# A projection by Strassen-Winograd products: the sums on VectorE, the stores by quarter, and the attention's first queries and keys loaded and normalised inside it

## The edit

In the projection, VectorE takes over from GpSimd the sums of the left operands and the two differences of weights (`form_sums`, `part`); GpSimd keeps the normalisation alone. The first pair is written out by itself on every engine, with its products in the order 0, 3, 1, 2, 5, 4, 6, the weight block b21 loaded second, and the second pair's transposes after products 4 and 6. In the opening iteration of a pass, VectorE adds the third result (`c12`, which lets the second bank be written again) ahead of the splits of operands 2 to 5, and the differences of weights are formed a pair earlier; from then on the order differs as the diff shows. Results are stored in quarters of 256 KB, each once it is clipped. During the third pass the first queries and keys are loaded, after the pair with q == 1, to the place where the attention has them, and normalised there; the attention's block signals the semaphores of those steps instead, and issues its small loads first. The low parts of the second half of the output weights are formed at the very end of the projection.

```diff
-    R_ORDER = (0, 2, 1, 3, 4, 5, 6)
+
+    FIRST = (0, 3, 1, 2, 5, 4, 6)
+    LATER = (0, 2, 1, 3, 4, 5, 6)
     C11, CLIP11, C22, CLIP22, C12, CLIP12, CLIP21 = range(1, 8)
     U1, V, U2, U3 = range(1, 5)
 
     def formed(p, j):
-        return 7 * p + R_ORDER.index(j) + 1
+        return 7 * p + (LATER if p else FIRST).index(j) + 1
+
+    def nth(it, j):
+
+        return 7 * it + (j if it else FIRST.index(j)) + 1
+
+    def differed(p, j):
+
+        return 4 * p + ({4: 1, 2: 2, 1: 3, 6: 4} if p else {1: 1, 4: 2, 2: 3, 6: 4})[j]
...
     def row(t):
+        if t >= NB:
+            return first_qk[:, t - NB, :]
...
             weights(0, 0, 0, b11, "b11")
+            weights(0, 1, 0, b21, "b21")
             weights(0, 0, 1, b12, "top")
             weights(0, 1, 1, b22, "top")
-            weights(0, 1, 0, b21, "b21")
...
                 if it >= 0:
                     if q == 1:
                         sp.wait_ge(s["r_lo"], 7 * p)
-                        sp.wait_ge(s["t14_done"], 2 * p)
+                        sp.wait_ge(s["t_done"], 4 * p)
                         weights(p, 0, 1, b12, "top")
+                        if p == PASSES:
+                            for i in range(2):
+                                sp.wait_ge(stored[i], (PAIRS + 1) * 16)
+                            sp.dma_start(first_qk[:, :, :], qkv[0, :, 0:2 * D].rearrange("p (a d) -> p a d", a=2)).then_inc(
+                                x_in[1], 16)
...
-                    for i in range(2):
-                        sp.wait_ge(s["combined"], 7 * it + (CLIP12, CLIP21)[i])
-                        sp.dma_start(qkv[2 * q + i, :, (p - 1) * D:p * D].rearrange("p (a n) -> p a n", a=2),
-                                     res[:, 2 * i:2 * i + 2, :]).then_inc(stored[i], 16)
-            for i in range(2):
-                sp.wait_ge(stored[i], ALL * 16)
+                    for i, clipped in ((0, CLIP11), (3, CLIP22), (1, CLIP12), (2, CLIP21)):
+                        sp.wait_ge(s["combined"], 7 * it + clipped)
+                        sp.dma_start(qkv[2 * q + i // 2, :, (p - 1) * D + i % 2 * N:(p - 1) * D + (i % 2 + 1) * N],
+                                     res[:, i, :]).then_inc(stored[min(i, 2)], 16)
+            for i in range(3):
+                sp.wait_ge(stored[i], ALL * (32 if i == 2 else 16))
...
-            def part(p, j, one):
-
-                weights_ready(pool, p, 2)
-                weights_ready(pool, p, 5 if j == 1 else 3)
-                if p:
-                    pool.wait_ge(s["mm_done"], 7 * (PAIRS * p - 1) + j + 1)
-                nc.gpsimd.tensor_tensor(r_raw[j][:, :, :], one[:, :, :], t2[:, :, :], ALU.subtract).then_inc(
-                    s["t14_done"], 1)
-
-            def add(n, i, to, one, other, op):
-                if n:
-                    pool.wait_ge(s["l_lo"], 7 * (n - 1) + (2, 3, 5, 6)[i])
-                nc.gpsimd.tensor_tensor(to, one, other, op).then_inc(s["summed"], 1)
-
-            normalise(0)
-            normalise(1)
-            for it in range(-1, ALL - 1):
-                n = it + 1
-                if (p := first_of(it)) is not None:
-                    part(p, 6, b21)
-                if (p := opens(it)) is not None:
-                    part(p, 1, b22)
-                left_ready(pool, n, 0)
-                add(n, 0, s1, a21, a22, ALU.add)
-                pool.wait_ge(s["summed"], 4 * n + 1)
-                add(n, 1, s2, s1, a11, ALU.subtract)
-                add(n, 2, s3, a11, a21, ALU.subtract)
-                pool.wait_ge(s["summed"], 4 * n + 2)
-                add(n, 3, s4, a12, s2, ALU.subtract)
-                if it + 2 < PAIRS:
-                    normalise(2 * it + 4)
-                    normalise(2 * it + 5)
+            for t in range(NB + 2):
+                normalise(t)
...
             def snap(it, which, bank, to, product_of):
-                act.wait_ge(s["mm_done"], 7 * it + product_of + 1)
-                if which in (U1, U2):
-                    act.wait_ge(stored[0], 16 * it) if it else None
-                elif which == U3:
-                    act.wait_ge(stored[1], 16 * it) if it else None
+                act.wait_ge(s["mm_done"], nth(it, product_of))
+                if it and which == V:
+                    act.wait_ge(s["combined"], 7 * (it - 1) + C22)
+                elif it and which == U3:
+                    act.wait_ge(stored[2], 32 * it)
                 elif it:
-                    act.wait_ge(s["combined"], 7 * (it - 1) + C22)
+                    act.wait_ge(stored[0 if which == U1 else 1], 16 * it)
                 nc.scalar.activation(to, bank, ACT.Copy).then_inc(s["snapped"], 1)
...
-            for it in range(-1, ALL):
-                n, run, go_on = it + 1, it >= 0, it + 1 < ALL
+            right_high(0, 0)
+            raw(0)
+            raw(1)
+            left_high(0, 0)
+            right_high(0, 3)
+            left_high(0, 3)
+            right_high(0, 1)
+            left_high(0, 1)
+            left_high(0, 2)
+            right_high(0, 2)
+            right_high(0, 5)
+            left_high(0, 5)
+            snap(0, U1, chain[0], res[:, 0, :], 0)
+            snap(0, V, bank_b, res[:, 4, :], 1)
+            snap(0, U2, chain[0], res[:, 1, :], 2)
+            right_high(0, 4)
+            left_high(0, 4)
+            left_high(0, 6)
+            right_high(0, 6)
+            snap(0, U3, chain[0], res[:, 3, :], 4)
+            raw(2)
+            raw(3)
+            for j in range(6):
+                left_high(1, j)
+            for it in range(1, ALL):
+                n, go_on = it + 1, it + 1 < ALL
                 first, opened = first_of(it), opens(it)
-                if run:
-                    left_high(it, 6)
-                    snap(it, U1, chain[it % 2], res[:, 0, :], 0)
+                left_high(it, 6)
...
             def differences(p):
 
                 dve.wait_ge(w_in["top"], 32 * (p + 1))
+                if not p:
+                    dve.wait_ge(s["t_done"], differed(0, 1))
                 nc.vector.tensor_tensor(b12[:, :, :], b22[:, :, :], b12[:, :, :], ALU.subtract).then_inc(s["t_done"], 1)
+                if not p:
+                    sum_for(0)
+
+            def sum_for(p):
                 dve.wait_ge(w_in["b11"], 16 * (p + 1))
-                dve.wait_ge(s["t_done"], 2 * p + 1)
+                dve.wait_ge(s["t_done"], differed(p, 4))
                 nc.vector.tensor_tensor(t2[:, :, :], b12[:, :, :], b11[:, :, :], ALU.add).then_inc(s["t_done"], 1)
+
+            def part(p, j):
+
+                if p:
+                    dve.wait_ge(s["mm_done"], 7 * (PAIRS * p - 1) + j + 1)
+                if p or j == 6:
+                    dve.wait_ge(s["t_done"], differed(p, 2))
+                    one, other = (b22 if j == 1 else b21), t2
+                else:
+                    one, other = b12, b11
+                if j == 6:
+                    dve.wait_ge(w_in["b21"], 16 * (p + 1))
+                else:
+                    dve.wait_ge(w_in["top"], 32 * (p + 1))
+                    dve.wait_ge(w_in["b11"], 16 * (p + 1))
+                nc.vector.tensor_tensor(r_raw[j][:, :, :], one[:, :, :], other[:, :, :], ALU.subtract).then_inc(
+                    s["t_done"], 1)
+
+            def add(n, i, to, one, other, op):
+                if n:
+                    dve.wait_ge(s["l_lo"], nth(n - 1, (1, 2, 4, 5)[i]))
+                nc.vector.tensor_tensor(to, one, other, op).then_inc(s["summed"], 1)
+
+            def form_sums(n):
+                left_ready(dve, n, 0)
+                add(n, 0, s1, a21, a22, ALU.add)
+                dve.wait_ge(s["summed"], 4 * n + 1)
+                add(n, 1, s2, s1, a11, ALU.subtract)
+                add(n, 2, s3, a11, a21, ALU.subtract)
+                dve.wait_ge(s["summed"], 4 * n + 2)
+                add(n, 3, s4, a12, s2, ALU.subtract)
 
             def combine(it, which, to, one, other):
                 nc.vector.tensor_tensor(to, one, other, ALU.add).then_inc(s["combined"], 1)
                 dve.wait_ge(s["combined"], 7 * it + which)
                 nc.vector.tensor_scalar(to, to, CLIP, -CLIP, ALU.min, ALU.max).then_inc(s["combined"], 1)
 
+            def c11(it):
+                dve.wait_ge(s["mm_done"], nth(it, 3))
+                dve.wait_ge(s["snapped"], 4 * it + U1)
+                combine(it, C11, res[:, 0, :], res[:, 0, :], bank_c)
+
+            def c22(it):
+                dve.wait_ge(s["snapped"], 4 * it + U3)
+                combine(it, C22, res[:, 3, :], res[:, 3, :], res[:, 4, :])
+
+            def c12(it):
+                dve.wait_ge(s["mm_done"], nth(it, 5))
+                combine(it, C12, res[:, 1, :], res[:, 1, :], bank_b)
+
+            def c21(it):
+                dve.wait_ge(s["mm_done"], 7 * it + 7)
+                if it:
+                    dve.wait_ge(stored[2], 32 * it)
+                nc.vector.tensor_scalar(res[:, 2, :], chain[it % 2], CLIP, -CLIP, ALU.min, ALU.max).then_inc(
```

(179 more changed lines are left out.)

27 lines of the change are left out of this document (2 added, 25 removed).

## The computation

```python
def _L0_attn_ref(hidden_states, Wqkv, q_ln_w, q_ln_b, k_ln_w, k_ln_b, Wout):
    B, S, _ = hidden_states.shape                       # 4 x 512 rows of 1024 in all: 16 blocks of 128
    qkv = jnp.einsum('bsd,ed->bse', hidden_states, Wqkv)
    qkv = jnp.clip(qkv, -CLIP_QKV, CLIP_QKV)
    q, k, v = jnp.split(qkv, [D_MODEL, 2 * D_MODEL], axis=-1)
    q = _layer_norm(q, q_ln_w, q_ln_b)
    k = _layer_norm(k, k_ln_w, k_ln_b)
    ...

def reference(x, ctx_4096, ...):
    x = x + _L0_attn_ref(_layernorm(x, axis=-1), L0_attn_Wqkv, ...)
    x = x + _L0_xattn_ref(_layernorm(x, axis=-1), ctx_4096, ctx_4096, ...)
    x = x + _L0_ffn_ref(_layernorm(x, axis=-1), ...)
    return x
```

## Baseline

| | us |
|---|---|
| time, median of 3 (lowest to highest) | 3135.51 (3135.17 to 3135.81) |
| the profiled execution's own time | 3136.8 |
| its span in the profile | 3135.0 |
| PE (TensorE) busy | 2898.9 (92%) |
| DVE (VectorE) busy | 2136.4 (68%) |
| ACT (ScalarE) busy | 1426.4 (45%) |
| POOL (GpSimd) busy | 1393.6 (44%) |
| TensorE's mean granted clock, of full speed | 0.974 |

### Its profile

How to read it: one execution, slowest core, us unless ns; L and a number is a source line. 1 busy time by engine, 2 the same in 40 slices (tenths; PEclk the granted TensorE clock), 3 DMA queues, 4 the chain that set the end, 5 groups by cost and what they waited for, 6 DMA issues and landing times. The chain is left out here.

```text
span 3135.0 us, 41256 instructions
## 1 busy us (share of the span) xinstructions
PE 2898.9 (92%) x14168; PEld 2203.8 (70%) x14168; DVE 2136.4 (68%) x3318; ACT 1426.4 (45%) x3203; POOL 1393.6 (44%) x1133
## 2 busy tenths in 40 slices
PE   5989989599999999999999779999999999799999
PEld 4768878366666666666666468888778888687787
DVE  6676665566666666666666676776766667688887
ACT  4343433456666666666666343333433333233332
POOL 5443432233333443333333434444243333778885
PEclk8999999899999999999999889999999999899999
DMA  3424332111111111111111213333522233733323
GB/s 141 181 108 155 115 148 108 68 48 48 47 47 47 47 47 59 48 47 47 54 47 47 104 61 126 115 114 114 175 88 88 88 115 108 226 104 107 106 81 128
DMA packets 100096, 293.75 MB, mean 94 GB/s; under 512 B 11649, under 2 KB 17793, under 8 KB 95361
## 3 DMA queue, kind: packets, MB, share of 16 engines
q1 hardware_dynamic: 99968, 292.09, 27.7%
HBM read 206.07 MB, written 85.98 MB: 93 GB/s over the span
## 5 line engine op out<-in xcount | busy, mean ns | idle before, releaser
L2070 PE MATMUL ff_room<-xy,ring 128*128 128x512 f32 x1860 | 445.3, 391 | 7.9 <-PEq L1134 7.9
L2070 PEld LDWEIGHTS ff_room<-xy,ring 128*128 128x128 f32 x1860 | 350.8, 189 | 81.2 <-issue 8.2
L2070 PE MATMUL ff_room<-xz,ring 128*128 128x512 f32 x1512 | 366.9, 392 | 12.8 <-ACT ends L1787 7.3
L2137 PE MATMUL ff_room<-w_hi,ring 128*128 128x512 f32 x1232 | 342.5, 395 | 23.2 <-DVE acc L1961 18.4
L2070 PEld LDWEIGHTS ff_room<-xz,ring 128*128 128x128 f32 x1512 | 286.0, 189 | 73.9 <-DVE ring L1471 9.7
L2137 PEld LDWEIGHTS ff_room<-w_hi,ring 128*128 128x128 f32 x1232 | 232.6, 190 | 77.8 <-issue 15.1
L1961 DVE TENSOR_TENSOR acc<-ff_room,acc 128x512 f32<-128x512 f32 x336 | 219.3, 685 | 64.6 <-PE ff_room L2137 63.9
L927 ACT ACTIVATE scores<-scores,neg_max 128x128 f32<-128x128 f32 x512 | 199.0, 390 | 106.8 <-DVE neg_max L708 104.9
L1787 ACT ACTIVATE ends<-ff_room 128x512 f32<-128x512 f32 x126 | 75.3, 598 | 378.2 <-PE ff_room L2070 378.2
L978 POOL TENSOR_TENSOR scores<-scores,row_rec 128x512 f32<-128x512 f32 x128 | 133.1, 1039 | 255.9 <-DVE row_rec L1050 255.9
L1907 DVE TENSOR_TENSOR ends<-ends,ff_room 128x512 f32<-128x512 f32 x168 | 115.2, 686 | 180.5 <-ACT ends L1787 167.3
(11 more groups left out here) (217 smaller groups left out, 6597.0 us busy)
## 6 DMA issues: line engine op xcount, KB each, us to landing
words<-in_w SPq DMA_DIRECT2D x86, 512.0 KB, 5.1
qkv<-qres SPq DMA_DIRECT2D x48, 512.0 KB, 2.7
hid<-ends SPq DMA_DIRECT2D x88, 256.0 KB, 3.3
hraw<-hid SPq DMA_DIRECT2D x20, 1024.0 KB, 5.2
qw<-in_w_attn SPq DMA_DIRECT2D x16, 1024.0 KB, 7.9
qx_raw<-xt SPq DMA_DIRECT2D x16, 1024.0 KB, 5.6
qk_in<-qkv SPq DMA_DIRECT2D x16, 1024.0 KB, 4.9
words<-in_w SPq DMA_DIRECT2D x88, 128.0 KB, 2.9
```

Of the source, the lines that this page charges most:

```text
L2070: last = nc.tensor.matmul(out.rearrange("p (a b) -> p a b", a=SETS), l, r, start=not onto and n == 0, stop=n == len(pairs) - 1, skip_group ...
L2137: last = nc.tensor.matmul(bank2(m, j, pair), l, r, start=onto is None and n == 0, stop=n == len(pairs) - 1, skip_group_check=onto is not None)
```

## On the chip

New time over old: 0.9886, so faster.

The changed kernel takes 3100.05 us (median of 4, 3097.94 to 3102.14) against 3135.66 us of the kernel before timed beside it: ratio 0.9886, 95% interval 0.9868 to 0.9903, so about 36 us less. The profiled executions span 3095.8 and 3135.0 us.

The account below looks back on a forecast made before the run. The prediction took TensorE as the limit in the first 590 us, with only its idle stretches to win. Gains of 12 + 20 + 3 = 35 us gave 3100 us, range 3086 to 3117.

Parts of the forecast that it names:

- the hand-over to the attention: Between last product group and first scores: load, statistics and normalisation leave the path; first scores at about 576, 12 us gained.
- the openings of passes two and three: Projection: VectorE's sum freeing the second bank moves ahead of some weight splits; 20 us of TensorE's waits gone.
- the start: Kernel start: first product no longer behind two VectorE differences, but second pair's sums come late; 3 us net, a guess.
- The shorter operations: Projection: VectorE takes on work, but its operations may shorten while GpSimd rests; a guess without its own size.
- the 32.7 us of waits: TensorE's waits up to 640 us: 21.7 for VectorE's sums of results, 11.0 for ScalarE's copies; 20 taken as gone.
- the small loads and the key blocks: Attention's start: small loads, g_sb last, then affine, key blocks and scores stay on the path; first scores at about 576.
- The way to a slower kernel: Projection: VectorE's four sums for each of 24 pairs lie on the path, 65 us, about 3165 us; slower 0.03.

## Looking back

### Why the prediction came out right in its time, and where its account was wrong

The forecast was 3100 us, the time 3100.05. Its terms were 12 us for the hand-over to the attention, 20 for the openings of passes two and three, and 3 for the start; the traces have 13.0, 21.1 and -2.1, and 5.5 us more in the pairs of the first pass, for which it had no term. That the sum fits so closely is luck: the start missed by 5.1 us, and the 5.5 without a term made up for it.

**The main cause.** Of the 37.6 us won ahead of the first scores, 24.6 come from the projection: 26.7 from its third pair on, less 2.1 lost before it. 21.1 of the 26.7 are won at the openings of passes two and three (the last pair of a pass and the first two of the next). The largest part of them is that GpSimd no longer works beside VectorE, the next that VectorE's sums of weights are formed a pair earlier. With these two and the place of the third result undone together, the stretch from the third pair on took 19.2 us longer and the kernel 3118.56 us. GpSimd's work alone put back cost 11.0 us there, of which its four long differences of weights were 5.6; the later sums of weights alone cost 6.2 us, as the left operand for the new pass was then loaded at 200.55 us instead of 195.89. The rest of the 19.2 arose only with them together: the split that the load has to wait for was then both queued behind 4.6 us of sums and stretched from 0.69 us to 4.76 by GpSimd's difference. GpSimd's work was never kept and only moved away from VectorE's, so how much of the 11.0 us is this clash and how much is GpSimd's own slowness is read from the traces: with its four differences alone back, one stretched split accounts for 4.4 of each 5.44 us of TensorE's waiting.

**The openings: right in their worth, wrong in their cause.** The prediction held that the third result stood behind splits of weights, and that moving it ahead freed its bank. With only that order undone the kernel took 3097.27 us, and the stretch from the third pair on 2.6 us less than with it. That step failed, and that its 20 us fit the 21.1 is luck. The wait for that result, up to 9.6 us, was real, but what ended it late was ahead of it in the queue: a clip of 0.43 us that took 4.46 us, and a left operand that had landed late. The shorter operations, which the prediction called a guess, were the largest single part. They also paid for the moved work: the splits of left operands take 116.3 us instead of 167.3 in all, and the four sums of the pairs add 66.0.

**The size of that term.** Twenty of the 32.7 us of waits were taken as gone. At the two openings TensorE's idle time fell by 17.3 us, from 24.8 to 7.5. The other 3.8 us there are for the most part TensorE's clock, which the prediction had left out. At 200 to 240 us the granted clock of the kernel before was 0.79 of full speed, and four matmuls took 2.08 us after a wait of 8.00 instead of 1.07, the lower of its two levels, 1.2 instead of 2.4 GHz. After the change it is 0.96 in that stretch, with one wait of 3.77 us in place of two of 4.74 and 8.00.

**The first pass: 5.5 us that no term had.** From the third pair to the last but one of the first pass, TensorE waited 2.9 us in the kernel before, 2.4 of them in five waits for VectorE's third result, and not at all in the kernel after. The other 2.6 us are matmuls that took longer, for the most part right behind these waits. In the kernel before VectorE came to that result right behind its statistics of the rows, and the change adds the result first:

```profile
134.75 0.68 DVE L414 TENSOR_TENSOR qres<-qres,qkv_acc 128x512 f32<-128x512 f32 x1
...
135.48 1.19 PE L493 MATMUL qkv_acc<-qr_hi,ql_hi 128*128 128x512 f32 x4 [0.47 <-DVE qres L414]
```

The kernel with GpSimd's work, the late sums of weights and the late third result all back kept this order and these 5.5 us. So none of those three parts made them; that the order of statistics and result did is likely, but no run undid it alone.

**The hand-over: right.** Load, statistics and normalisation were on the path. With them alone put back into the attention, the first scores came 11.4 us later, 10.8 of them after the projection's end, and the kernel took 3109.79 us. The remaining 2.2 of the 13.0 us go with the attention's earlier start after the last matmul (5.8 us instead of 8.8). The forecast that the small loads and the key blocks would then bound that stretch, with the first scores some 16 us after the block begins, was borne out at 15.2 us, but by another load than the prediction named: g_sb was issued 3.3 us after the block's first instead of 5.8, and ScalarE waited for wqk, which is issued behind it and lands at 543.85 us, 8.3 us after the block begins.

**The start: a guess of 3 us that was -2.1.** The first product starts 4.7 us earlier (15.37 instead of 20.02 us), but the second pair's transposes now stand after the sixth and the last product of the first, and TensorE waits 4.37 us for that pair's first split from VectorE and 2.42 us for rows to transpose. Its third product starts at 73.65 us against 73.13. Its first four matmuls then take 1.85 us, near the lower level of the clock, and the third pair starts at 89.87 us against 87.81. The same code came 2.3 us later still in another execution.

**The way to a slower kernel**, VectorE's sums on the path in all 24 pairs for 65 us, did not come about: in the changed kernel TensorE is busy for 120.0 of 120 us between the two openings and for 130.0 of 130 after the second.

**The clash of the two engines.** The Trainium skill says in "SBUF — State Buffer", section "Who interferes with whom", that VectorE and GpSimd share one pair of ports under an exclusive lock: whichever starts first holds it for its whole instruction, and an operation of VectorE with two SBUF inputs contends with one of GpSimd that reads SBUF. The traces agree. A split of 0.69 us took 4.82 beside a GpSimd operation of 4.60 us, both ending within 0.6 us of each other. Where VectorE was first, GpSimd paid: 6.45 us, with VectorE's 2.29 us operation begun 0.33 us before it. The additions that read one operand from PSUM kept 0.68 us with GpSimd at work (22 of them in the kernel before).

**What stays open.** With GpSimd's work, the late sums of weights and the late third result all back, the projection from the third pair on was still 7.5 us shorter than in the kernel before. 5.5 of these are the first pass's, told above, and about 2 lie at the two openings. For those 2 the stores by quarter and VectorE's other order are left; neither was tried alone, nor was the first pair's order.

### What to carry to other kernels

When a short operation of VectorE shows a long duration, look for the GpSimd operation beside it before looking at the order of the queue: four GpSimd operations of 4.8 to 6.4 us cost this kernel 5.6 us, and taking the work over on VectorE was cheaper than sharing. An operation that frees a buffer for a load belongs ahead of work for the next stage, as a delay there passes on through the load to the engine that waits for it. And a step that only the first item of a stage needs can be done within the stage before, if its data are already written: that was 11.4 us here.

### What the runs showed of the hardware

- One tiny GpSimd operation on 128x1 elements took 3.32 us beside VectorE's 32 multiplications of 128x128 (4.42 us in all), and 0.19 us where VectorE was not at them. It stood on the path to the first scores.
- VectorE's clip, a tensor_scalar with one SBUF input, was held too: 4.46 us instead of 0.43. It is not only operations with two SBUF inputs that wait for GpSimd. The Trainium skill, "SBUF — State Buffer", section "Who interferes with whom", lists tensor_scalar among those that can run in a two-port mode and so contend; the 0.43 us for 512 elements from SBUF, against 0.68 us for an addition of the same size and 0.68 us for a tensor_scalar that reads PSUM, fits a faster mode, though the trace does not name the mode.
- An idle TensorE lost more than the idle time: around the second pass's opening, 12.7 us without matmuls came with a granted clock of 0.79 over 40 us. The matmuls of the two pairs around it took 3.7 us longer than in the kernel after, where it idled for 3.8 us there.
- The start of the kernel, where TensorE waits between products, is not the same in every execution: with the same code up to there, the third pair began at 89.9 us in one and at 92.1 in another, because four matmuls at 55 us took 1.15 us in one and 2.05 in the other, and the granted clock from 55 to 65 us was 0.93 of full speed against 0.66. Where two kernels are compared by single traces, the mark to start from lies behind such a stretch.
